# Two scatter columns moved from GpSimd's indirect DMAs to single-row DMAs of the sync engine

## What was changed

The columns 9 and 11, which belong to turn 2, are no longer scattered by GpSimd. Their runs' unfinished rows get the rows of columns of turn 46 as targets. SP stores their 256 values to a DRAM list and loads the 256 row numbers to one partition. From turn 8 to turn 44 it takes seven rows a turn: it loads seven values to SBUF two turns ahead, reads seven row numbers to registers, and issues one DMA a row to `out`. It does so after the `load_kept` of the same turn. The waits on `scattered` expect two scatters less for slot 2, and GpSimd waits for all of SP's rows before turn 46. SP's loop now begins at turn 8.

```diff
+    OWN = slice(2 * G + 1, 3 * G, 2)
+    OWN_TURN = 2
+    SPARE = slice((TURNS - 3) * G + 1, (TURNS - 2) * G, 2)
+    OWNED = P * (G // 2)
+    SHARE = 7
+    BEGIN = 2 * RING
...
+            def keep_own():
+
+                own = Turn(sp, 0, OWN_TURN)
+                wait_turn(sp, value_ready, own)
+                for k in range(G // 2):
+                    sp.dma_start(own_values[:, k, :], value[:, own.j, 2 * k + 1, :]).then_inc(own_kept, 16)
+
+            def load_own(t):
+
+                if owned(t) == 0:
+                    return
+                if not isinstance(t.i, int) or RING * t.i + t.j >= BEGIN + RING:
+                    sp.wait_ge(own_written[t.j], t.linear(16 * SHARE, 16 * SHARE * (t.shift - BEGIN // RING)))
+                sp.dma_start(own_list[SHARE * t.j:SHARE * t.j + owned(t), :],
+                             own_values.rearrange("p e d -> (p e) d")[bass.ds(first_owned(t), owned(t)), :]).then_inc(
+                                 own_loaded[t.j], 16)
+
+            def write_own(t):
+                if owned(t) == 0:
+                    return
+                _, rows = nc.values_load_multi_w_load_instructions(
+                    own_idx[0:1, bass.ds(first_owned(t), owned(t))], engines=[mybir.EngineType.SP], min_val=0, max_val=N - 1,
+                    skip_runtime_bounds_check_because="each is the row of a node")
+                sp.wait_ge(own_loaded[t.j], t.linear(16, 16 * (t.shift + 1 - BEGIN // RING)))
+                for k, row in enumerate(rows):
+                    at = SHARE * t.j + k
+                    sp.dma_start(out[bass.ds(row, 1), :], own_list[at:at + 1, :]).then_inc(own_written[t.j], 16)
+
             def load_later(t):
-                if not isinstance(t.i, int) or not t.within(RING):
+                early = isinstance(t.i, int) and t.within(BEGIN)
+                if not early or not t.within(RING):
                     load_kept(t)
-
-            run_turns(sp, load_later, TURNS, TURNS)
+                if not early:
+                    load_own(t.back(-2))
+                    write_own(t)
+                elif t.is_number(RING + OWN_TURN):
+                    keep_own()
+                elif t.is_number(BEGIN - 1):
+
+                    sp.wait_ge(own_listed, 2 * 16)
+                    wait_scattered(sp, scattered, Turn(sp, 0, OWN_TURN), G, G // 2)
+                    sp.wait_ge(own_kept, 16 * G // 2)
+                    for k in range(2):
+                        load_own(Turn(sp, 0, BEGIN + k))
+
+            run_turns(sp, load_later, TURNS - 2 * RING - 1, TURNS, BEGIN)
...
+                if t.is_number(TURNS - 3):
+                    for j in range(RING):
+                        pool.wait_ge(own_written[j], 16 * own_until(j, TURNS))
+                wait_scattered(pool, scattered, t.back(2), G, G // 2)
...
+                    if t.is_number(OWN_TURN) and tile % 2:
+                        continue
...
+            linked(far_rows)
+            V.tensor_tensor(target[:, OWN], idx[:, 0, SPARE], idx[:, 0, OWN], ALU.subtract)
```

More of the change, by code:

```diff
@@ L84, in wait_slot, with wait_scattered, run_turns @@
         eng.wait_ge(semaphores[turn.j], turn.count(16 * count))
[L87 to L91, removed]
+def wait_scattered(eng, semaphores, turn, tiles, own):
+    if turn.exists():
+        less = 16 * own if turn.j == 2 else 0
+        eng.wait_ge(semaphores[turn.j], turn.linear(16 * tiles, 16 * tiles * (turn.shift + 1) - less))
+def run_turns(eng, body, looped, turns, first=RING):
+    for k in range(first):
+        body(Turn(eng, k // RING, k % RING))
+    with eng.Fori(first // RING, looped // RING) as i:
         known = {}
@@ L219, in gnn_layer @@
         scatter_idx = sb("scatter_idx", [P, RING, G], I32)
+        own_idx = sb("own_idx", [1, OWNED], I32)
+        own_list = sb("own_list", [RING * SHARE, D])
         key = sb("key", [P, 1])
@@ L232, in gnn_layer @@
         column_rows = nc.dram_tensor("column_rows", [LONG, 2 * D], F32).ap()
+        own_rows = nc.dram_tensor("own_rows", [P, G // 2], I32).ap()
+        own_values = nc.dram_tensor("own_values", [P, G // 2, D], F32).ap()
         y_keep = nc.dram_tensor("y_keep", [D, TURNS * G * P], F32).ap()
@@ L352, in gnn_layer @@
         scattered = sems("scattered")
+        own_listed = sem("own_listed")
+        own_kept = sem("own_kept")
+        own_loaded = sems("own_loaded")
+        own_written = sems("own_written")
         run_kept = sem("run_kept")
@@ L368, in gnn_layer, with first_owned, owned, own_until @@
         CONST_MADE = 12
+        def first_owned(t):
+            return t.linear(RING * SHARE, SHARE * (RING * t.shift + t.j - BEGIN))
+        def owned(t):
+            start = first_owned(t)
+            return max(0, min(SHARE, OWNED - start)) if isinstance(start, int) else SHARE
+        def own_until(j, turns):
+            return sum(max(0, min(SHARE, OWNED - SHARE * (k - BEGIN))) for k in range(BEGIN + j, turns, RING))
         def load_long(eng, k, table, loaded):
@@ L471, in _ @@
                 turn(Turn(sp, 0, k))
+            sp.wait_ge(runs_ready, 1)
+            sp.dma_start(own_rows, run_idx[:, OWN], allow_slow_non_contiguous=True).then_inc(own_listed, 16)
             wait_turn(sp, y_ready, Turn(sp, 0, NODE_TURNS - 1), PIECES)
@@ L479, in _ @@
                 turn(Turn(sp, 0, k))
+            sp.wait_ge(own_listed, 16)
+            sp.dma_start(own_idx[:], own_rows.rearrange("(o p) e -> o (p e)", o=1)).then_inc(own_listed, 16)
             for n in range(RING):
                 wait_slot(sp, keep_stored, Turn(sp, 0, TURNS - 1).back(n), 1)
+            def keep_own():
[3 more added lines that the diff above has]
+                    sp.dma_start(own_values[:, k, :], value[:, own.j, 2 * k + 1, :]).then_inc(own_kept, 16)
@@ L492, in _ @@
+            run_turns(sp, load_later, TURNS - 2 * RING - 1, TURNS, BEGIN)
             last = Turn(sp, 0, TURNS - 1)
             for n in range(1, RING):
-                wait_slot(sp, scattered, last.back(n), G)
+                wait_scattered(sp, scattered, last.back(n), G, G // 2)
             sp.wait_ge(scattered[last.j], last.count(16 * G) - 16)
@@ L574, in scatter @@
             def scatter(t):
-                wait_slot(pool, scattered, t.back(2), G)
+                if t.is_number(TURNS - 3):
+                    for j in range(RING):
+                        pool.wait_ge(own_written[j], 16 * own_until(j, TURNS))
+                wait_scattered(pool, scattered, t.back(2), G, G // 2)
                 wait_turn(pool, sidx_staged, t)
@@ L605, in _ @@
             for n in range(1, RING):
-                wait_slot(pool, scattered, end.back(n), G)
+                wait_scattered(pool, scattered, end.back(n), G, G // 2)
             with pool.If(falls_seen):
@@ L1055, in _ @@
                 far = 2 * G + j * STEP
-                V.tensor_tensor(target[:, j::G], idx[:, 0, far:far + FREE - G + 1:G], idx[:, 0, j:FREE:G], ALU.subtract)
+                far_rows = V.tensor_tensor(target[:, j::G], idx[:, 0, far:far + FREE - G + 1:G], idx[:, 0, j:FREE:G],
+                                           ALU.subtract)
+            linked(far_rows)
+            V.tensor_tensor(target[:, OWN], idx[:, 0, SPARE], idx[:, 0, OWN], ALU.subtract)
             dve.wait_ge(falls_summed, 1)
@@ L1302, in messages @@
                 if not t.is_number(0):
-                    wait_slot(dve, scattered, t.back(RING), G)
+                    wait_scattered(dve, scattered, t.back(RING), G, G // 2)
+                    if t.j == OWN_TURN and not t.is_number(OWN_TURN):
+                        dve.wait_ge(own_kept, 16 * G // 2)
                     dve.wait_ge(const_made, CONST_MADE)
```

## The computation

```python
# x (100000, 64), src and dst (25000,) sorted by dst, edge_attr (25000, 64)
h = relu(layernorm(x))
z = concat([h[dst], h[src], edge_attr], axis=1)
signal = softplus(batchnorm(z @ W_core.T + b_core))
gate = sigmoid(batchnorm(z @ W_filter.T + b_filter))
out = x + h + segment_sum(gate * signal, dst)
```

## Baseline

| what | value |
|---|---|
| median of 3 runs | 766.98 us (766.12 to 767.72) |
| profiled execution | 764.93 us, its span 763.1 us |
| GpSimd (POOL) busy | 562.7 us (74%) |
| scatters in the second pass | 195 indirect DMAs, 2.2 us from issue to landing |
| y_keep loads by SP | 48 of 128 KB, 2.6 us from issue to landing |
| second pass, granted TensorE clock | 0.5 |

### One profiled run, no edit

How to read it: one execution, slowest core, us unless ns; L and a number is a source line. 1 busy time by engine, 2 the same in 40 slices (tenths; PEclk the granted TensorE clock), 3 DMA queues, 4 the chain that set the end, 5 groups by cost and what they waited for, 6 DMA issues and landing times. The chain is left out here.

```text
span 763.1 us, 9159 instructions
## 1 busy us (share of the span) xinstructions
PE 409.3 (54%) x1210; PEld 223.8 (29%) x1210; DVE 564.6 (74%) x1210; ACT 381.8 (50%) x884; POOL 562.7 (74%) x608
## 2 busy tenths in 40 slices
PE   1657666665666566766656766754333333333310
PEld 0323333333333233333323333443222222222200
DVE  2799888999999988889998998786445544554440
ACT  1454455545544444454555444488665566556610
POOL 7777777777777777777777777547777777777774
PEclk9985867888888877577887777965555555555555
DMA  5265555555555555555555543311111111111000
GB/s 153 65 179 161 172 171 164 169 169 173 165 168 153 159 153 161 171 170 170 170 166 168 158 149 113 102 50 63 53 52 47 53 53 50 50 53 53 28 24 13
DMA packets 51505, 89.98 MB, mean 118 GB/s; under 512 B 17380, under 2 KB 24618, under 8 KB 51492
## 3 DMA queue, kind: packets, MB, share of 16 engines
q1 hardware_dynamic: 32396, 70.64, 28.7%
q0 software_dynamic: 18896, 19.08, 10.7%
q10 hardware_dynamic: 199, 0.13, 0.1%
HBM read 51.54 MB, written 38.43 MB: 118 GB/s over the span
## 5 line engine op out<-in xcount | busy, mean ns | idle before, releaser
L539 POOL DMA_INDIRECT ends<-in_x,gather_idx x358 | 337.8, 944 | 109.1 <-issue 108.8
L596 POOL DMA_INDIRECT out<-edge,scatter_idx x156 | 151.1, 969 | 60.4 <-issue 36.0
L876 PE MATMUL var_ps<-ends_sq,mean_of 128*128 128x512 f32 x96 | 76.3, 888 | 87.7 <-ACT ends_sq L694 83.4
L702 ACT ACTIVATE node_ln<-node_var,eps 128x17 f32<-128x17 f32 x46 | 14.3, 310 | 211.0 <-DVE node_var L1110 211.0
L868 PE MATMUL centred_ps<-ends_t,centre_of 128*128 128x512 f32 x96 | 65.3, 767 | 45.4 <-ACT ends_t L659 45.3
L1144 DVE SCALAR_TENSOR_TENSOR row_ps<-node_y,row_ps 128x448 f32<-128x448 f32 x138 | 74.5, 540 | 12.2
L982 PE MATMUL turned_ps<-ident,ends_t 128*128 128x128 f32 x194 | 53.5, 430 | 44.9 <-ACT ends_t L776 39.5
L881 PE MATMUL pre_ps<-edge_t,wt_edge 128*128 128x256 f32 x192 | 75.8, 539 | 0.8 <-ACT pre L679 0.8
L1153 DVE TENSOR_TENSOR node_y<-row_ps,nodes 128x448 f32<-128x448 f32 x138 | 73.5, 532 | 3.2
L1305 DVE COPY scatter_idx<-run_idx 128x4 int32 (+1 forms) x48 | 8.3, 174 | 89.3 <-DMA out<-edge,scatter_idx 89.3
L895 PE MATMUL pre_ps<-ends_h,wt_nodes 128*128 128x512 f32 x96 | 70.0, 821 | 0.6 <-DVE ends_h L1162 0.6
(11 more groups left out here) (193 smaller groups left out, 790.5 us busy)
## 6 DMA issues: line engine op xcount, KB each, us to landing
nodes<-in_x SPq DMA_DIRECT2D x45, 544.0 KB
out<-node_y SPq DMA_DIRECT2D x45, 544.0 KB, 3.1
y_keep<-keep_t SPq DMA_DIRECT2D x48, 128.0 KB, 2.7
nodes<-y_keep SPq DMA_DIRECT2D x48, 128.0 KB, 2.6
ends<-in_x,gather_idx POOLq DMA_INDIRECT x358, 2.7
edge<-in_edge_attr SPq DMA_DIRECT2D x48, 88.0 KB
out<-edge,scatter_idx POOLq DMA_INDIRECT x195, 2.2
edge<-in_edge_attr SPq DMA_DIRECT2D x49, 40.0 KB
```

Source lines behind the costliest of these rows:

```text
L539: pool.indirect_dma_start(out=ends[:, t.j, tile, side, :], out_offset=None, in_=x, in_offset=bass.IndirectOffsetOnAxis(ap=index, axis=0),) ...
L596: pool.indirect_dma_start(out=out, out_offset=index, in_=value[:, t.j, tile, :], in_offset=None).then_inc(scattered[t.j], 16)
L876: nc.tensor.matmul(var_ps[:], mean_of[:], ends_sq[:], start=True, stop=True).then_inc(var_done, 1)
```

## A guess before measuring

GpSimd's scatters bound the second pass; two fewer gain 2.5 us, giving 764.5 us, but SP's 7.0 us turn against a 5.6 us break-even adds 36 x 1.4 = 50 us: 815 us, range 764 to 848 us.

## Measured

New time over old: 1.022, so slower.

The changed kernel takes 783.98 us (median of 4, 782.36 to 784.65) against 766.66 us before; the ratio is 1.022, with a 95% interval of 1.0208 to 1.0233. It is slower, by 17.3 us. The profiled executions took 784.65 and 764.93 us, with spans of 782.9 and 763.1 us, so the traces differ by 19.8 us, somewhat more than the medians.

The account below looks back on a forecast made before the run.

Parts of the forecast that it names:

- GpSimd is the limit of the second pass, and two columns are worth 2.5 us: Second pass: GpSimd's scatters, 1.27 us a column, hold up everything else; taking two columns away gains 2.5 us.
- SP's turn would be longer than GpSimd's, and GpSimd would wait for values behind late kept loads: Second pass: SP's turn of about 7.0 us against GpSimd's 5.1 us makes SP 50 us late, and GpSimd waits.
- head start: Second pass: SP begins turn 8 near 520 us, GpSimd reaches it at about 541 us; turn 44's load needed by about 721 us.
- A single row would cost SP 0.68 us: SP's turn, second pass: 0.54 us to issue a row plus 0.14 us between rows; seven rows take 4.8 us.
- Reading the row numbers would cost 0.65 us, 1.04 us with its surroundings: SP's turn, second pass: reading the row numbers to registers adds 0.65 us, or 1.04 us with what surrounds it.
- The sum of SP's turn, 7.0 us, and the loss of 36 x 1.4 = 50 us: Second pass: rows, register read, kept load and values make about 7.0 us; over 36 turns SP falls 50 us late.
- break-even turn of 5.6 us: Second pass: with SP's turn at 5.6 us, turn 44's kept load, at 520 + 36 S, comes just when needed, about 721 us.
- the way to a faster kernel: Second pass: rows issue in 0.35 us, SP's turn stays below 5.6 us, kernel takes 764.6 us; chance of faster 0.22.

## Review

### Why the prediction was right in its mechanism and wrong in its size

The change made the kernel 17.3 us slower, 783.98 us against 766.66 us. The forecast was slower too, but by 48 us, to 815 us. There are two causes. The sync engine (SP) needs 6.0 us for a turn (a kept load from `y_keep`, seven values, seven row numbers, seven single-row DMAs) against GpSimd's 5.1 us, which costs 12.7 us in the second pass. And the store of 256 row numbers in 4-byte pieces delays the last gathers of the first pass and costs about 8 to 9 us. Against them stands the gain of two scatters, 2.5 us. With the store moved to the start of the first pass the kernel took 775.64 us, with SP's turn shortened to four rows (half of the rows left out) 772.2 us, and with both 762.57 us, where the kernel before took 764.91 us beside them. Each edit alone takes away nearly what the trace gives for its cause: the span of the profiled execution fell from 782.9 us to 773.9 us with the store moved, to 770.9 us with four rows, and to 760.5 us with both.

**GpSimd is the limit of the second pass, and two columns are worth 2.5 us: right.** Scatters follow each other every 1.27 us before and after. With the store moved and four rows a turn the gain measured is 2.3 us.

**SP's turn would be longer than GpSimd's, and GpSimd would wait for values behind late kept loads: right.** The trace shows it as forecast: no added wait in the first half of the second pass, while SP uses up its head start, and from 658 us on one wait of about 1 us a turn. TensorE's transposes of the node's part, which had waited for VectorE before, now wait for the kept loads (44.2 us). With four rows a turn these waits are gone (245.5 us from first to last scatter, in place of 258.2 us).

**A single row would cost SP 0.68 us: wrong, and this is the term that failed most.** It was taken from the rows of the first pass's DMAs from DRAM to DRAM, each 0.54 us to issue. A row from SBUF to DRAM took 0.227 us to issue, and seven span 2.74 us, so one comes every 0.42 us. Seven cost 2.7 us and not 4.8 us. The two have the same 256 bytes and both take a row number from a register, but in the first pass the destination moves with the loop as well: the trace has two register moves for each of those DMAs and one for each of these. What part of the difference this makes wasn't tried. This term alone is 2.1 us of a turn too high, 76 us in 36 turns.

**Reading the row numbers would cost 0.65 us, 1.04 us with its surroundings: wrong the other way.** That was a read of two values. Seven values took mostly 1.65 us, 2.0 us from the end of the previous DMA to the first row. Reads of four values took only 0.47 us in the run with four rows a turn. The seven-value reads that start at a multiple of four values in the list took 1.1 us, so the number of values may not be all of it. This read is what made SP the slower side: by an estimate from these rows, with 1.04 us for it SP's turn would have been 6.0 - 0.96 = 5.0 us, below the 5.6 us up to which its head start lasts to the end. The Trainium skill, in "DMA: Bandwidth & Descriptors", section "Latency and other measured facts", gives a floor of about 600 ns for such a load. The reads of four values at 0.47 us lie below it here, so the measurement decides, and the 1.65 us for seven shows that a floor isn't the whole cost.

**The sum of SP's turn, 7.0 us, and the loss of 36 x 1.4 = 50 us: wrong by its terms.** SP's turn was 6.0 us. The head start was judged about right, but its start was not: turn 8 began at 528.9 us and not near 520 us, since the first scatter was itself 9.7 us late, which moved both sides alike. The break-even turn of 5.6 us for SP stands up to a sum with the real turn: 36 x (6.0 - 5.6) = 14 us, against 12.7 us measured. A loss that is a small difference of two times, multiplied by 36, turns an error of 1.0 us in 7.0 us into one of 36 us in the time.

**The store of the row numbers was left out: the step that was missing.** The sum has no term for this small DMA of SP at the end of the first pass, and gives no reason for leaving it out. But there nothing hides a late gather: the last gathers feed the last product, the statistics over all edges, and only then the first scatter. With this store alone added to the kernel before, the time rose from 764.91 us to 773.14 us, the gathers landed in 11.0 us in place of 2.7 us, and the first scatter began at 513.5 us in place of 504.3 us. Part of it is TensorE's clock: after the wait for the gathers the changed kernel was granted 0.55 for some 4 us where the kernel before had 1.00, which cost 1.3 us. At turn 3 of the first pass the same store cost nothing visible. By chance this missing cost made the miss smaller: with the store moved there the change took 775.64 us, still further from the 815 us forecast.

That a row would cost so little, 0.35 us to issue with little around it, that SP's turn stays below 5.6 us was named as the way to a faster kernel. The row came about as named, 0.227 us to issue and 0.42 us with what is around it, but the register read took back 1 us a turn.

### What to carry to other kernels

When work is moved to an idle engine, what counts is its whole turn against the limiting engine's turn, and how many turns its head start lasts: here 0.4 us a turn over break-even cost more than five times the gain. Take the price of an issue from rows with the same kind of source and destination and the same number of values, for both the row DMA and the register read were off by about a factor of two here. Keep stores in 4-byte pieces away from the joint between two passes, even if they move only a kilobyte; put them where a ring of buffers hides a late landing, or store neighbouring values as one larger piece: with 8-byte pieces the same 1,024 bytes delayed the gathers by 2.2 us in place of 8.3 us, in one execution.

### What the runs showed of the hardware that wasn't expected

- A store from SBUF to DRAM of 256 pieces of 4 bytes, 0.6 us to issue, raised the landing time of indirect gathers of another queue from 2.7 us to 11.0 us. 128 such pieces raised it to 7.5 us, and 128 pieces of 8 bytes to 4.9 us (one execution each). The Trainium skill, in "DMA: Bandwidth & Descriptors", section "Why small descriptors are slow (HBM only)", puts the penalty down to a fixed overhead for each packet and the metadata of each descriptor. By that rule the two stores of 128 pieces should delay alike; they don't (4.8 us and 2.2 us), so the overhead of a piece isn't all of it here.
- A read of values from SBUF to SP's registers took 0.47 us for four values and 1.65 us for seven (0.65 us for two, at another place of the kernel). Seven values from a multiple of four in the list took 1.1 us. Number and place of the values weren't separated.
- SP issued single rows of 256 bytes from SBUF to DRAM every 0.42 us, where single rows from DRAM to DRAM took 0.54 us each with 0.28 us between two. The latter have two register moves each, the former one.
- 256 single-row DMAs in the second pass left the scatters' median landing at 2.2 us, as before, so they show no contention with the scatters in the DMA engines.
- After waiting 7.8 us for the late gathers TensorE was granted 0.55 from 499 to 503 us; the kernel before, which waited 1.0 us there, had 1.00 from 491 to 495 us.
